# A decoder layer on one core: the first norm's statistics on ScalarE, a new order on POOL in heads 8 to 15, and the first residual added by TensorE

## The edit

The first norm's statistics leave DVE (`bn_stats`, `bn_aggr` and two small operations in `finish`): ACT sums x and then the squares of x minus its mean, by two passes with an accumulated output, a batch further ahead (for batch b + 2 behind the hidden products of batch b); POOL makes the mean and the root from them, behind its last work of `finish` instead of at head 9. x is loaded apart from its transpose, and earlier. In heads 8 to 15 POOL and DVE work in another order, the fourth tile of the rope is taken up earlier, and two of the third norm's transposes go to bank 7. The rows of x that `residual1` added on DVE are brought into the projection's banks by PE, as a product with the identity matrix, ahead of the projection; DVE takes the statistics and the norm from PSUM, and ACT copies the sum to `res`. Each projection tile has a bank of its own, and the four transposes of the second norm share bank 4. As the statistics run two batches ahead, the loop holds batches 1 to 5 and batch 6 is written out behind it.

```diff
         CONSTS = 12 * 16
         AHEAD = 8
-        PROJ_BANK = (0, 1, 2, 0)
-        TR2_BANK = (4, 1, 2, 0)
+        PROJ_BANK = (0, 1, 2, 3)
+        TR2_BANK = 4
...
                              xT3[:].rearrange("p k t -> p (k t)")).then_inc(xh_stored, 16)
 
-            def load_next(b):
-
-                sp.wait_ge(rstd1_ready, at(b, 2, 2))
+            def next_x(b):
+
+                sp.wait_ge(sq1_ready, at(b, NT, NT))
                 sp.sem_inc(passed, 1)
+                load_x(b + 1)
+
+            def next_xT(b):
+
                 sp.wait_ge(qkv_done, at(b, NT, NT))
                 sp.sem_inc(passed, 1)
-                load_x(b + 1)
+                load_xT(b + 1)
 
             def batch(b, first, last, more):
...
@@ -547,32 +560,7 @@
                 ins.then_inc(signal, 1)
                 dve.wait_ge(signal, at(b, per, steps[kind]))
 
-            FRONT, NORM, DIVIDE = NT * 2 + 2, NT, NG * 2
-
-            def moments(src, i, kind, signal, b, per, ready):
-
-                link(nc.vector.bn_stats(stats[:, i, :], src[:, i, :]), kind, signal, b, per)
...
-                                        ALU.subtract, ALU.mult).then_inc(ready, 1)
-
-            def norm1(b):
-
-                steps["front"] = 0
-                dve.wait_ge(x_loaded, at(b, 16, 16))
-                for i in range(NT):
-                    ins = nc.vector.bn_stats(stats1[:, i, :], x_in[:, i, :])
-                link(ins, "front", front_step, b, FRONT)
-                dve.sem_inc(passed, 1)
-                for i in range(NT):
-                    ins = nc.vector.bn_aggr(mv1[:, i, :], stats1[:, i, :])
-                link(ins, "front", front_step, b, FRONT)
-                dve.sem_inc(passed, 1)
-                nc.vector.tensor_scalar(var1[:, 0, :], mv1[:, :, 1], 1e-5, None, ALU.add)
...
@@ -677,17 +665,16 @@
                 if g % 2 == 1:
                     nc.vector.transpose(yn[:, g // 2, :], pairT[:]).then_inc(yn_ready, 1)
 
-            def residual1(b, i):
-                if i == 0:
-                    dve.wait_ge(res_loaded, at(b, 16, 16))
+            def moments2(b, i):
                 dve.wait_ge(proj_done, at(b, NT, i + 1))
-                nc.vector.tensor_tensor(res[:, i, :], res[:, i, :], ps[:, PROJ_BANK[i], 0:C], ALU.add).then_inc(x1_ready, 1)
-                dve.wait_ge(x1_ready, at(b, NT, i + 1))
-                moments(res, i, "norm", norm_step, b, NORM, var_ready)
+                link(nc.vector.bn_stats(stats[:, i, :], ps[:, PROJ_BANK[i], 0:C]), "norm", norm_step, b, NORM)
+                dve.sem_inc(passed, 1)
+                nc.vector.bn_aggr(mv[:, i, :], stats[:, i, :]).then_inc(var_ready, 1)
 
             def norm2(b, i):
                 dve.wait_ge(rstd_ready, at(b, NT, i + 1))
-                normalize(xn, res, i, xn2_ready)
+                nc.vector.tensor_scalar(xn[:, i, :], ps[:, PROJ_BANK[i], 0:C], mv[:, i, 0:1], rstd[:, i:i + 1],
+                                        ALU.subtract, ALU.mult).then_inc(xn2_ready, 1)
 
             def activate(b, f, act):
...
                 steps["norm"] = 0
+                if more:
+                    steps["front"] = 0
                 n = b + 1
                 act = act_of(more)
                 if before is not None:
                     norm3(before, 2)
+                    norm3(before, 3)
                 divide(b, 0)
-                if before is not None:
-                    norm3(before, 3)
                 if more:
-                    norm1(n)
                     rope_in(n, 0)
                     rope_in(n, 1)
                 take(b, 1)
                 divide(b, 1)
                 if more:
                     rope_in(n, 2)
-                    rope_inverse(n, 0)
-                    rope_norm(n, 0)
+                    for i in range(2):
+                        rope_inverse(n, i)
+                        rope_norm(n, i)
                 take(b, 2)
                 divide(b, 2)
                 if more:
-                    rope_inverse(n, 1)
-                    rope_norm(n, 1)
                     aug_low(n, 0)
                     rope_inverse(n, 2)
                     rope_norm(n, 2)
-                    aug_low(n, 1)
                 if before is not None:
                     router(before)
+                if more:
+                    rope_in(n, 3)
+                    aug_low(n, 1)
                 take(b, 3)
                 divide(b, 3)
                 if more:
                     query_T(n, 0)
-                residual1(b, 0)
-                residual1(b, 1)
+                moments2(b, 0)
+                moments2(b, 1)
                 norm2(b, 0)
-                residual1(b, 2)
+                moments2(b, 2)
                 norm2(b, 1)
-                residual1(b, 3)
+                moments2(b, 3)
                 norm2(b, 2)
                 norm2(b, 3)
                 if more:
-                    rope_in(n, 3)
                     query_T(n, 1)
-                    aug_low(n, 2)
+                    rope_inverse(n, 3)
+                    rope_norm(n, 3)
                 for f in range(NF):
                     activate(b, f, act)
                     if more:
                         if f == 0:
...
@@ -828,10 +817,12 @@
             begin(0, None)
             finish(0, True, None)
             begin(1, 0)
-            with dve.Fori(1, B - 1) as it:
+            with dve.Fori(1, B - 2) as it:
                 finish(it, True, it - 1)
                 begin(it + 1, it)
-            finish(B - 1, False, B - 2)
+            finish(B - 2, True, B - 3, False)
+            begin(B - 1, B - 2)
+            finish(B - 1, False, B - 2, False)
             router(B - 1)
             dve.wait_ge(logits_ready, B)
...
@@ -1086,10 +1077,21 @@
                                          ps[:, 0:3, :].rearrange("p b c -> p (b c)")[:, lo:hi],
                                          ACT.Exp).then_inc(exp_done, 1)
 
+            def total1(b, i):
+                sc.wait_ge(x_loaded, at(b, 16, 16))
+                nc.scalar.activation(xn[:, i, :], x_in[:, i, :], ACT.Identity, accum_out=sum1[:, i:i + 1]).then_inc(sum1_ready, 1)
+
+            def spread1(b):
+                sc.wait_ge(mean1_ready, at(b, 1, 1))
+                for i in range(NT):
+                    nc.scalar.activation(xn[:, i, :], x_in[:, i, :], ACT.Square, bias=mean1[:, i:i + 1], scale=1.0 / 16,
+                                         accum_out=var1[:, 0, i:i + 1]).then_inc(sq1_ready, 1)
+
             def norm2_T(b, i):
                 sc.wait_ge(tr2_done, at(b, NT, i + 1))
                 nc.scalar.copy(x2T[:, :, i * P:(i + 1) * P],
-                               ps[:, TR2_BANK[i], 0:C].rearrange("p (k t) -> p k t", k=KC)).then_inc(x2T_ready, 1)
+                               ps[:, TR2_BANK, 0:C].rearrange("p (k t) -> p k t", k=KC)).then_inc(x2T_ready, 1)
+                nc.scalar.copy(res[:, i, :], ps[:, PROJ_BANK[i], 0:C]).then_inc(x1_ready, 1)
 
             def total3(b, i):
...
+                            norm3_T(before, h - 11)
                     if more:
                         if h in (9, 10, 11):
                             qk_out(n, h - 9)
-                        if h == 13:
+                        if h == 12:
                             for i in range(3):
                                 rope_root(n, i)
-                        if h in (14, 15):
-                            aug_high(n, h - 14)
+                        if h == 13:
+                            aug_high(n, 0)
                 if more:
                     qk_out(n, 3)
+                    aug_high(n, 1)
+                    rope_root(n, 3)
                     v_out(n, 0, b)
                     key_T(n, 0)
                     aug_high(n, 2)
@@ -1178,7 +1188,6 @@
                     norm2_T(b, i)
                 if more:
                     key_T(n, 1)
-                    rope_root(n, 3)
                 for f in range(NF):
                     sc.wait_ge(h_done, at(b, NF, f + 1))
...
                             key_T(n, 3)
+                        if f >= 4 and stats:
+                            total1(b + 2, f - 4)
+                if stats:
+                    spread1(b + 2)
+                    sc.wait_ge(sq1_ready, at(b + 2, NT, NT))
...
 
+            def minus_mean1(b):
+                pool.wait_ge(sum1_ready, at(b, NT, NT))
+                pool.sem_inc(passed, 1)
+                nc.gpsimd.tensor_scalar(mean1[:], sum1[:], -1.0 / (16 * C), None, ALU.mult).then_inc(mean1_ready, 1)
+
             def root1(b):
 
-                pool.wait_ge(var1_ready, at(b, 1, 1))
+                pool.wait_ge(sq1_ready, at(b, NT, NT))
+                pool.sem_inc(passed, 1)
+                nc.gpsimd.tensor_scalar(var1[:, 1, :], var1[:, 0, :], 1e-5, 1e-12, ALU.add, ALU.mult).then_inc(var1_ready, 1)
+                nc.gpsimd.tensor_scalar(var1[:, 0, :], var1[:, 0, :], 1e-5, None, ALU.add).then_inc(var1_ready, 1)
```

(136 more changed lines are left out.)

33 lines of the change are left out of this document (15 added, 18 removed).

## The computation

```python
# x [8, 512, 256]; 16 heads of 16; the context of 1024 rows serves as w1, v1 and w2
x = x + attention(layernorm(x))      # rope, RMS norm of q and k, causal softmax, W_proj
x = x + (gelu(h) * h) @ ctx          # h = layernorm(x) @ ctx.T
x = x + moe(layernorm(x))            # sigmoid router, top 2 of 8 experts, and a shared expert

def layernorm(x, eps=1e-05):
    m, v = mean(x), var(x)
    return (x - m) / sqrt(v + eps)
```

## Where the time went without the edit

| | |
|---|---|
| median of 3 runs | 1508.43 us (1505.12 to 1512.28) |
| profiled execution, own time | 1506.7 us |
| its span | 1505.0 us |
| busy: PE, PEld | 1312.2 us (87%), 888.5 us (59%) |
| busy: DVE, ACT, POOL | 959.3 us (64%), 700.8 us (47%), 695.3 us (46%) |
| chain that ended last | PE 56%, DVE 13%, POOL 10%, issue 8%, ACT 5%, DMA 4% |

### Its profile

The page is one execution under the profiler, slowest core; times in us unless marked ns, Lnnn a source line. Parts: engine busy times, 40 slices in busy tenths (PEclk is TensorE's granted clock), DMA queues, the critical chain, the costliest instruction groups (busy, mean ns, idle before and its releaser), DMA issues.

```text
span 1505.0 us, 32516 instructions
## 1 busy us (share of the span) xinstructions
PE 1312.2 (87%) x9538; PEld 888.5 (59%) x9539; DVE 959.3 (64%) x2514; ACT 700.8 (47%) x1307; POOL 695.3 (46%) x1231
## 2 busy tenths in 40 slices
PE   5688979889898897988977898896999999999993
PEld 2245545355454554544535565555888888888882
DVE  5868878688687786877832653434565565565551
ACT  3464765647556466564543565552332332322320
POOL 5161643615527146272433256763555555555551
PEclk9699999999999999999988999998999999999997
DMA  4000220301203003030132364552232232332234
GB/s 150 29 1 29 70 72 2 113 28 42 99 1 112 28 15 125 1 112 0 57 126 83 134 181 112 135 145 80 43 49 42 49 49 44 47 49 45 46 48 126
DMA packets 61778, 102.26 MB, mean 68 GB/s; under 512 B 7711, under 2 KB 51181, under 8 KB 59197
## 3 DMA queue, kind: packets, MB, share of 16 engines
q1 hardware_dynamic: 44685, 80.99, 17.0%
q0 software_dynamic: 17024, 20.53, 8.7%
HBM read 74.30 MB, written 31.60 MB: 70 GB/s over the span
## 4 chain that ended last, share of the span: by engine, by line
PE 56%; DVE 13%; POOL 10%; issue 8%; ACT 5%; DMA 4%; DVEq 0%; SPq 0%; ACTq 0%; POOLq 0%
PE ps L1884 14%; PE ps L1870 14%; PE ps L1638 6%; PE ps L1552 4%; PE ps L1627 4%; PE ps L1598 3%; POOL slot_dram L1425 3%; DVE ps L650 3%; DMA work_region<-in_wu 3%; PE ps L1580 2%; POOL weights_region L1343 2%; PE ps L1803 2%; PE ps L1788 2%; POOL weights_region L1322 2%; POOL weights_region L1432 1%
## 5 line engine op out<-in xcount | busy, mean ns | idle before, releaser
L1262 ACT ACTIVATE work_region<-ps,bup 128x256 f32<-128x256 f32 x312 | 131.1, 471 | 319.2 <-PE ps L1870 315.9
L650 DVE CUSTOM_DVE_ANT_0 ps<-ps,work_region 128x512 f32<-128x512 f32 (+3 forms) x512 | 234.8, 525 | 17.9 <-PE ps L1552 16.0
L1884 PE MATMUL ps<-weights_region,work_region 128*128 x1872 | 218.6, 273 | 5.6 <-issue 1.0
L1870 PE MATMUL ps<-work_region,weights_region 128*128 128x256 f16 x1872 | 212.3, 274 | 1.1 <-DVE work_region L991 1.1
L1343 POOL TENSOR_SCALAR_AFFINE_SELECT weights_region<-weights_region 128x128 f32<-128x128 f32 x512 | 148.5, 318 | 118.6 <-ACT weights_region L1085 115.6
L1085 ACT ACTIVATE weights_region<-ps 128x512 f32<-128x512 f32 (+1 forms) x256 | 167.2, 703 | 74.0 <-PE ps L1580 72.9
L1884 PEld LDWEIGHTS ps<-weights_region,work_region 128*128 128x128 f16 x1872 | 177.3, 98 | 38.0 <-issue 16.9
L1870 PEld LDWEIGHTS ps<-work_region,weights_region 128*128 x1872 | 183.9, 98 | 23.3 <-issue 1.4
L1471 POOL DMA_INDIRECT res_dram<-work_region,g_dest x78 | 134.8, 1728 | 81.2 <-DVE work_region L1013 63.4
L1552 PE MATMUL ps<-weights_region 128*128 128x512 f16 (+3 forms) x512 | 112.0, 312 | 19.8 <-DVE work_region L650 18.0
L1627 PE MATMUL ps<-work_region,weights_region 128*128 128x512 f32 x256 | 119.4, 607 | 4.1 <-ACT work_region L1091 4.1
(11 more groups left out here) (174 smaller groups left out, 2099.6 us busy)
## 6 DMA issues: line engine op xcount, KB each, us to landing
work_region<-in_x SPq DMA_DIRECT2D x16, 512.0 KB, 3.9
weights_region<-in_ctx SPq DMA_DIRECT2D x8, 1024.0 KB, 6.8
weights_region<-in_ctxT SPq DMA_DIRECT2D x8, 1024.0 KB, 9.0
work_region<-in_wu SPq DMA_DIRECT2D x8, 1024.0 KB, 7.4
work_region<-in_wd SPq DMA_DIRECT2D x8, 1024.0 KB
work_region<-in_xT SPq DMA_DIRECT2D x8, 512.0 KB, 4.4
x_dram<-work_region SPq DMA_DIRECT2D x8, 512.0 KB, 3.4
xh_dram<-work_region SPq DMA_DIRECT2D x8, 512.0 KB, 3.2
```

The costliest lines, as they stand in the source:

```text
L650: ins = nc.vector.tensor_tensor_reduce(ps[:, 3 + r, c:c + w], ps[:, 3 + r, c:c + w], mask[:, T - w:T], 1.0, -BIG, ALU.add, ALU.max, mx[:, ...
L1262: nc.scalar.activation(m_gelu[:, q % 2, f % 2, :], ps[:, q, (f % 2) * MB:(f % 2 + 1) * MB], ACT.Gelu, bias=bup[:, bass.ds(e, 1), f:f + 1]. ...
L1870: ins = nc.tensor.matmul(ps[:, f // 2, (f % 2) * MB:(f % 2 + 1) * MB], weights[:, 0, w, bass.ds(e, 1), c:c + P].rearrange("p o n -> p (o n)"),
L1884: ins = nc.tensor.matmul(ps[:, 4 + u, i * C:(i + 1) * C], a[:, f, i * P:(i + 1) * P], weights[:, 1, w, bass.ds(e, 1), f * C:(f + 1) * C].r ...
```

## A guess before measuring

Bound: PE's idle 11.6 us a batch, half of it latency left alone. Masks 3 us plus 2.5 us behind the projection minus 0.5 us charged: 5 us over seven batches, 35 us, giving 1473 us; 1452 to 1494 in 8 of 10 cases.

## Timing with the edit

The edit saved 0.95% of the run time.

The changed kernel takes 1493.41 us (median of 6 runs, 1489.14 to 1494.89), the kernel before 1507.72 us beside it (6 runs, 1504.01 to 1512.28): ratio 0.9905, 95% interval 0.9884 to 0.9926. That is 14.3 us faster. The profiled execution took 1489.7 us of its own, with a span of 1487.9 us.

The account below looks back on a forecast made before the run.

Parts of the forecast that it names:

- The last masks come 3 us earlier: Heads 8 to 15: with the new order the last masks, which release the last values, come about 3 us earlier.
- 2.0 us of roots off POOL: Heads 8 to 15: the change takes 2.00 us of roots off POOL, part of the masks' gain.
- 2.5 us behind the projection: Behind the projection: four DVE adds of 0.43 us and a 1.25 us table load leave, 2.97 us, 2.5 us taken.
- The price of the identity products: Ahead of the projection: PE gains four products, 1.8 us, mostly in its wait for the last divide; 0.5 us charged.
- PE's clock: Where PE idles less, the clock, held up, might add a little; no size given.
- The case for slower, 1515 us: POOL's cast waits (heads 9, 10) and ACT's extra copies each return 2 us, plus instruction loads: 1515 us; slower 0.06.

## Review

### Why the prediction was wrong

The forecast was 35 us, with 1473 us and a range from 1452 to 1494 us; 14.3 us came, at 1493.4 us, less than half, and just inside that range. The direction was right.

**The main cause.** The gain comes from taking the first norm's statistics off DVE, where they stood ahead of the next batch's rope in heads 8 to 15. With them back on DVE and their roots on POOL, and all else changed, the kernel took 1505.4 us, ratio 1.002 to the kernel before. Two things keep it small. Behind the projection, where the prediction had counted 2.5 us a batch, nothing came. And POOL's new order of the same heads costs about as much as the whole change gained: with that order alone undone, the kernel took 1473.2 us, ratio 0.980.

The forecast for seven batches beside the profiled executions, whose spans differ by 17.1 us; the first three rows run from the first projection to the last:

| stretch | forecast | measured |
|---|---|---|
| heads, up to the last values | -21 us | -13.2 us |
| projection to the fourth transpose | -17.5 us | +3.9 us |
| last values to the projection | +3.5 us | +0.6 us |
| ahead of the first projection | in the heads' 21 us, in part | -3.8 us |
| behind the last projection | 0 | -4.6 us |

**"The last masks come 3 us earlier."** The mechanism was right, and the size would have been. POOL's masks do release the last values. With POOL's old order the stretch that holds the heads fell by 3.7 us a batch (71.1 to 67.4 us). With the new one it fell by 2.2 us. The prediction took the new order for a help or neutral here and counted POOL's wait for ACT's casts only in its case for a slower kernel. That wait is real: 1.3 us a batch at the second `xh_low` (a subtraction on POOL for the third norm), which POOL, busy from there to the last masks, never makes up. Why the statistics matter is a wait too: with them on DVE, POOL stood still for 2.6 to 2.9 us until they were done. The prediction also counted 2.0 us of roots off POOL as a gain; putting as much work back at the same place cost nothing (1488.7 us, ratio 0.9895), because it ran in POOL's waits for ACT. That the kernel with POOL's old order took 1473 us, the very number of the forecast, is luck: it has no gain behind the projection either, and of the 33.4 us by which its span is shorter than before, 7.3 us lie in the shared expert, which no edit touches.

**"2.5 us behind the projection."** This is the step that failed: four adds on DVE (0.4 us each) and one table load on ACT (1.25 us) were to leave the stretch from the projection to the front's fourth transpose, and 2.5 of their 3.0 us were counted. The stretch became 0.2 us longer at full clock (17.9 to 18.2 us) and 0.6 us on average. I added them up as if the stretch were a chain of DVE and ACT. But PE's own work in it is 14.8 us; it grew to 15.7, while PE's idle time fell only from 3.2 to 2.5 us. Three things stood in the way:

- PE's own queue. Behind the start of the hidden products PE has four of them and the third transpose to do, and waited 0.9 us in the 9.0 us up to the fourth. So the table load of 1.25 us had at most 0.9 us to give, and the changed order put another DVE wait of 0.7 us there (`aug_low` of the third tile now stands behind the first `activate`). Before at the fourth transpose, after at the third:

```profile
511.69 1.07 PE L1540 MATMUL ps<-identh,work_region 128*128 128x128 f16 x16 [0.89 <-DVE work_region L609]
...
593.06 1.07 PE L1575 MATMUL ps<-identh,work_region 128*128 128x128 f16 x16 [0.72 <-DVE work_region L597]
```

- The place of the identity products. They fill the wait for the last divide, in which the third value product stood before; that one, 0.9 us, moved behind the projection, so the first transpose of the second norm starts 5.2 us after the projection instead of 4.3.
- The single bank. Each transpose of the second norm now waits for ACT to empty the bank of the one before. With two banks by turns the hidden products started 8.5 us after the projection instead of 9.4, and the kernel took 1480.5 us, ratio 0.985.

**The price of the identity products.** 0.5 us a batch was charged. The stretch ahead of the projection grew by 0.2 us, and the value product that made room for them took 0.9 us behind it: 1.1 us together. With the four products done twice, the stretch ahead of the projection grew by another 1.6 us, so the first four had filled the wait and no more fits. Without them the kernel took 1500.7 us, so beside POOL's rope sum they are worth about 11 us, by a way that the prediction didn't have: with the residual added on DVE, its last norm reads SBUF while POOL sums the fourth rope tile, and takes 1.35 us instead of 0.41. Holding POOL's sum back until that norm was done brought the same kernel to 1494.9 us, within the noise of the changed kernel (ratios 0.9931 and 0.9905).

**PE's clock.** The prediction hoped for a little from it. It went both ways: the kernel before keeps full clock behind the projection in every loop turn, the changed one fell to the lower level (0.50 granted) there in three batches, 0.8 us each (19.0 instead of 18.2 us). With the second norm's transposes in two banks, and with the identity products doubled, it fell there in no batch; but nor did it with POOL's old order, whose instructions there are the same, so the waits alone don't explain it. With the residual added on DVE, the loop turns that kept full clock behind the projection had the lower one all the way from the last values to the next projection, and took 9.0 us for it instead of about 7.

**Not in the sum:** the front of batch 0, which had the same statistics ahead of its rope and is now done 1.8 us earlier.

**The case for slower, 1515 us,** doesn't add up. Two waits of 2 us each in seven batches take back 28 of the 35 us and leave 1501 us, so loading the written-out batch's instructions would have had to cost another 14 us, for which no row was given.

What is open: the fix of POOL's order and the two banks were not run together, and why the clock falls in some turns with the same instructions and not in others was not settled. The shared expert, where nothing changed, took 4.0 us less than before in the changed kernel, and between 210.5 and 219.3 us over all nine profiled executions; no run isolates the cause.

### What to carry to other kernels

Before removing a wait is counted, add up what the engine that ends the stretch has to do itself between the two marks: the gain is bounded by its idle time there, and a moved instruction takes its time along. In an engine with a fixed order, work that waits for a partner's later instruction should stand behind all that is ready: two small subtractions moved one head ahead, with the rope sums behind them, cost this kernel about half of what it gains without them. Work taken from an engine is only worth what isn't refilled with waits; try it by putting the same work back with nobody waiting for it.

### What the runs showed of the hardware

- A DVE norm of 128x256 elements from SBUF to SBUF, started 0.06 us behind a POOL sum of 128x512, took 1.35 us instead of 0.41 us, in all seven batches where the two met, and ended 0.16 us behind POOL's end (308.17 + 1.25 and 308.23 + 1.35); the same norm with its input in PSUM took 0.54 us beside the same POOL instruction. The Trainium skill, "SBUF — State Buffer", section "Who interferes with whom", has the rule: `tensor_scalar`, which this norm is, can run in a mode that also takes the pair of ports which DVE shares with GpSimd, and whichever of the two engines comes second is blocked for the whole of the other's instruction. This trace agrees: the norm does not end before POOL's instruction does.
- Reading PSUM made that norm slower where no long POOL instruction ran beside it: 0.51 to 0.55 us against 0.38 to 0.42. The Trainium skill, "VectorE: DVE Perf Modes", section "Why PSUM operands drop a tier", says that a PSUM operand rules out the faster modes for fp32, the type here; the rows agree in direction. Here the slower form was the better one.
- PE's granted clock fell to 0.50 of full speed, 1.2 instead of 2.4 GHz, shortly behind the short waits of the second norm's transposes, in some turns of the changed kernel and not in others with the same instructions and nearly the same waits. The timeline's first eight matrix instructions of the hidden products in a turn with the fall and in one without:

```profile
494.09 5.39 PE L1665 MATMUL ps<-work_region,weights_region 128*128 128x512 f32 x8 [0.54 <-ACT work_region L1092]
...
588.64 3.69 PE L1665 MATMUL ps<-work_region,weights_region 128*128 128x512 f32 x8 [0.54 <-ACT work_region L1092]
```

The windows view of the first of the two turns, ahead of the fall and in it:

```profile
490.00:494.00 4.00, 2.29 (x25) 1.62 (x23) 3.23 (x8) 2.98 (x10) 2.52 (x4) 1.00 0.40 131
...
496.00:498.00 2.00, 2.00 (x4) 0.91 (x3) 0.23 (x1) 1.05 (x2) 0.00 (x0) 0.50 0.00 0
```

PE was busy for 2.29 of the 4.00 us ahead of it. That by itself is no sign of a fall: in the kernel before, 2.26 of 4.00 us at the same place (498 to 502 us) were followed by full clock. The eight instructions took 1.7 us more, of which the stretch kept 0.8: without the fall PE waits 0.7 us for DVE behind them.
